# Packing 77-key heads into 128-wide blocks in two cross-attentions

### Which function is being tuned?

```python
x = x + xattn0(layernorm(x), ctx)      # 8 heads
x = x + moe0(layernorm(x))
x = x + xattn1(layernorm(x), ctx)      # 16 heads
...
def xattn(x, context, Wq, Wk, Wv, Wo, bo):
    q, k, v = heads(x @ Wq), heads(context @ Wk), heads(context @ Wv)
    attn = softmax(einsum('bhid,bhjd->bhij', q, k) * scale)   # 128 x 77 for a head
    return einsum('bhij,bhjd->bhid', attn, v) @ Wo + bo
```

### What does the change do?

Heads' 77 keys are laid side by side without gaps and cut into blocks of 128 regardless of heads: 8 heads are 616 columns in 5 blocks, 16 heads are 1232 columns in 10 blocks, the rest of the last block being zero. Values are made like the keys, as (width x keys) for two sequences at a time with foldV as the stationary operand, kept transposed, and turned by TensorE in blocks of 128. The probabilities are transposed in the same blocks, and the sum over heads runs over blocks with 128 rows. The output bias goes into the first copy of values, divided by the number of heads in that copy, since each head's probabilities sum to one; the separate addition of the bias on VectorE goes. The values' copies are on ScalarE. The ring has four banks, and its order in a step is keys, turned values, new values, probabilities. The scores of 16 heads are made in three parts (6, 6 and 4 heads), those of 8 heads in two.

```diff
-            for i in range(2):
-                ins = pe.matmul(dst[:, 2 * i * S2:2 * (i + 1) * S2], foldT[:, (h + i) * P:(h + i + 1) * P],
+        def products(pe, fold_w, done, first_seq, dst, h, n_heads):
+
+            for i in range(n_heads):
+                ins = pe.matmul(dst[:, 2 * i * S2:2 * (i + 1) * S2], fold_w[:, (h + i) * P:(h + i + 1) * P],
                                 ctxT[:, ds(first_seq * S2, 2 * S2)], start=True, stop=True)
-            ins.then_inc(a.s.t_ps, 1)
+            ins.then_inc(done, 1)
...
+        def copy_values(act, a, q, src, h, n_heads):
+            dst, src = pair_of(values(a, q), h, n_heads), product_of(src, n_heads)
+            if h == 0:
+
+                nc.scalar.activation(dst, src, ACT.Identity, bias=ybias_n[:, a.layer:a.layer + 1])\
+                  .then_inc(a.s.vt_sb, 1)
+            else:
+                nc.scalar.copy(dst, src).then_inc(a.s.vt_sb, 1)
...
-        RING = (4, 5, 6)
+        RING = (3, 4, 5, 6)
...
                 if within(n, 1, NB + 1):
 
-                    pe.wait_ge(s.ctx, n)
-                    for c in range(C):
-                        ring_free(pe, a, n, 1, c)
-                        pe.matmul(ring(a, 1, c)[0:S2, :], ctx_b[:, 1 - u, 0:S2], foldV[:, c * BANK:(c + 1) * BANK],
-                                  start=True, stop=True).then_inc(s.v_ps, 1)
+                    pe.wait_ge(s.vt_sb, (n + u) * C)
+                    for c, (first, count) in enumerate(a.turn_chunks):
+                        ring_free(pe, a, n, "r", c)
+                        for i in range(count):
+                            ins = pe.transpose(ring(a, "r", c)[:, i * P:(i + 1) * P],
+                                               a.vt[:, was // 2, was % 2, (first + i) * P:(first + i + 1) * P],
+                                               ident[:, :])
+                        ins.then_inc(s.v_ps, 1)
+                if within(n, 0, NB - 2):
+
+                    for c, (h, k) in enumerate(a.product_chunks):
+                        ring_free(pe, a, n, "v", c)
+                        products(pe, foldV, s.vt_ps, n + 2 - u, ring(a, "v", c), u * a.heads // 2 + h, k)
+                if within(n, 1, NB + 1):
 
                     pe.wait_ge(s.probs, n)
-                    for c in range(C):
-                        ring_free(pe, a, n, 2, c)
-                        for i in range(4):
-                            h = 4 * c + i
-                            ins = pe.transpose(ring(a, 2, c)[0:S2, i * P:(i + 1) * P],
-                                               score[:, 1 - u, h * S2:(h + 1) * S2], ident[:, :])
+                    for c, (first, count) in enumerate(a.turn_chunks):
+                        ring_free(pe, a, n, "p", c)
+                        for i in range(count):
+                            ins = pe.transpose(ring(a, "p", c)[:, i * P:(i + 1) * P],
+                                               score[:, 1 - u, (first + i) * P:(first + i + 1) * P], ident[:, :])
                         ins.then_inc(s.pt_ps, 1)
...
-                    for h in range(a.heads):
-                        ins = pe.matmul(bank[7][:, 0:D], probsT[:, h * P:(h + 1) * P], vals[:, h * D:(h + 1) * D],
-                                        start=(h == 0), stop=(h == a.heads - 1))
-                    ins.then_inc(s.y_ps, 1)
+                    for c in range(C):
+                        add_up(n, c)
...
-                for c in range(C):
-                        dve.wait_ge(s.v_ps, (n - 1) * C + c + 1)
-                        dve.tensor_copy(vals[:, c * BANK:(c + 1) * BANK], ring(a, 1, c)[0:S2, :]).then_inc(s.v_sb, 1)
...
-                    dve.tensor_tensor(x, x, a.bias, ALU.add).then_inc(s.x, 1)
...
+        attn = [Attention(0, 0, 8, ((0, 4), (4, 4)), ((0, 2), (2, 2)), ((0, 3), (3, 2))),
+                Attention(1, 2, 16, ((0, 6), (6, 6), (12, 4)), ((0, 3), (3, 3), (6, 2)), ((0, 4), (4, 4), (8, 2)))]
```

More of the change, by code:

```diff
@@ L183, in __init__ @@
         self.bias = sem("bias")
+        self.ybias = sem("ybias")
         self.cleared = sem("cleared")
@@ L323, in build, with __init__ @@
         class Attention:
-            def __init__(self, layer, phase, heads):
+            def __init__(self, layer, phase, heads, score_chunks, product_chunks, turn_chunks):
                 self.layer, self.phase, self.heads = layer, phase, heads
-                self.chunks = heads // 4
+                self.chunks = len(score_chunks)
+                self.score_chunks, self.product_chunks, self.turn_chunks = score_chunks, product_chunks, turn_chunks
+                self.wide = sum(k for _, k in turn_chunks) * P
+                self.xt_chunk = next(c for c, (_, k) in enumerate(score_chunks) if k == 4)
                 self.load = (loads.attn0, loads.attn1)[layer]
                 o = 0 if layer else 7168
+                vt = raw[:, o:o + 4 * self.wide] if layer else raw[:, 7168:7168 + 4 * self.wide]
+                self.vt = vt.rearrange("p (q t n) -> p q t n", q=2, t=2)
+                self.vt_pads = vt.rearrange("p (m n) -> p m n", m=4)[:, :, heads * S2:self.wide]
                 self.wqT = raw[0:HD, o:o + heads * D].rearrange("p (h d) -> p h d", h=heads)
@@ L359, in build, with values @@
-        vals = work[0:S2, 1232:3280]
-        probsT = work[0:S2, 3280:5328]
-        RING = (4, 5, 6)
+        def values(a, q):
+            return a.vt[:, q, :, 0:a.heads * S2].rearrange("p t (h j) -> p t h j", h=a.heads)
+        def products(pe, fold_w, done, first_seq, dst, h, n_heads):
+            for i in range(n_heads):
+                ins = pe.matmul(dst[:, 2 * i * S2:2 * (i + 1) * S2], fold_w[:, (h + i) * P:(h + i + 1) * P],
+                                ctxT[:, ds(first_seq * S2, 2 * S2)], start=True, stop=True)
+            ins.then_inc(done, 1)
@@ new lines, in pair_of, with product_of, copy_keys @@
+        def pair_of(dst, h, n_heads):
+            return dst[:, :, h:h + n_heads, :].rearrange("p t h j -> p h t j")
+        def product_of(src, n_heads):
+            return src[:, 0:2 * n_heads * S2].rearrange("p (h t j) -> p h t j", h=n_heads, t=2)
+        def copy_keys(act, a, q, src, h, n_heads):
+            nc.scalar.copy(pair_of(keys(a, q), h, n_heads), product_of(src, n_heads)).then_inc(a.s.t_sb, 1)
+        def copy_values(act, a, q, src, h, n_heads):
[5 more added lines that the diff above has]
+                nc.scalar.copy(dst, src).then_inc(a.s.vt_sb, 1)
@@ L363, in ring, with ring_place @@
+        vals = work[:, 0:1280]
+        probsT = work[:, 1280:2560]
+        RING = (3, 4, 5, 6)
+        def ring_place(a, kind, c):
+            return "krvp".index(kind) * a.chunks + c
         def ring(a, kind, c):
-            return bank[RING[(kind * a.chunks + c) % 3]]
+            return bank[RING[ring_place(a, kind, c) % 4]]
         def ring_free(pe, a, n, kind, c):
[L370 to L379, removed]
+            s, C = a.s, a.chunks
+            places = {ring_place(a, k, i): (k, i) for k in "rkpv" for i in range(C)}
+            m, i = n, ring_place(a, kind, c) - 4
+            while True:
+                if i < 0:
+                    m, i = m - 1, i + 4 * C
+                if isinstance(m, int) and m < 0:
+                    return
+                was, c0 = places[i]
+                if within(m, 1, NB + 1) if was in "rp" else within(m, 0, NB - 2):
+                    break
+                i -= 4
@@ L381, in attn_fold_pe @@
+            done = {"r": s.v_sb, "k": s.t_sb, "p": s.pt_sb, "v": s.vt_sb}[was]
+            at_least(pe, done, (m + (-1 if was in "rp" else 2)) * C + c0 + 1)
         def attn_fold_pe(pe, a):
-            s = a.fold_s
-            pe.wait_ge(a.load, 16 * 4)
+            s, F = a.fold_s, a.heads // 4
+            pe.wait_ge(a.load, 16 * 5)
             pe.wait_ge(const.ready, 3)
-            for j in range(2 * a.chunks):
+            for j in range(2 * F):
                 if j >= 3:
@@ L393, in attn_fold_pe @@
                 ins.then_inc(s.fold_ps, 1)
-            pe.wait_ge(s.fold_sb, 2 * a.chunks)
+            pe.wait_ge(s.fold_sb, 2 * F)
         def attn_fold_act(act, a):
-            for j in range(2 * a.chunks):
+            F = a.heads // 4
+            for j in range(2 * F):
                 act.wait_ge(a.fold_s.fold_ps, j + 1)
-                c = j % a.chunks
-                dst = foldT if j < a.chunks else foldV
+                c = j % F
+                dst = foldT if j < F else foldV
                 nc.scalar.copy(dst[:, c * BANK:(c + 1) * BANK], bank[FOLD[a.layer][j % 3]][0:DC, :])\
@@ L410, in attn_pe @@
             pe.wait_ge(loads.ctx, 16)
-            for c in range(2 * C):
-                at_least(pe, s.t_sb, c - 2)
-                key_products(pe, a, 0, bank[RING[c % 3]], 2 * c)
-            pe.wait_ge(s.t_sb, 2 * C)
+            for j in range(2 * C):
+                h, k = a.product_chunks[j % C]
+                h += (j // C) * a.heads // 2
+                at_least(pe, s.t_sb, j - 1)
```

(120 more changed lines are left out.)

34 lines of the change are left out of this document (13 added, 21 removed).

### What did one profiled run look like?

The page is one execution under the profiler, slowest core; times in us unless marked ns, Lnnn a source line. Parts: engine busy times, 40 slices in busy tenths (PEclk is TensorE's granted clock), DMA queues, the critical chain, the costliest instruction groups (busy, mean ns, idle before and its releaser), DMA issues.

```text
span 1795.1 us, 27106 instructions
## 1 busy us (share of the span) xinstructions
PE 1428.8 (80%) x7871; PEld 1058.4 (59%) x7872; DVE 1056.6 (59%) x2890; ACT 628.6 (35%) x1341; POOL 374.7 (21%) x605
## 2 busy tenths in 40 slices
PE   7999963049979999999995899775099873777679
PEld 5777753027757777777765666554066642555545
DVE  4888874000038888888886366676223234777653
ACT  3444421014424444444432233342033332444331
POOL 1111122730022222222202000112700073222120
PEclk9999976569989999999995699895599955788879
DMA  8000010113310000000003000001111110000001
GB/s 224 18 0 0 0 36 16 53 60 106 100 30 10 12 9 12 9 9 12 9 4 147 1 9 9 0 4 38 51 33 41 37 36 12 1 0 0 1 1 47
DMA packets 56146, 53.64 MB, mean 30 GB/s; under 512 B 12363, under 2 KB 46459, under 8 KB 55355
## 3 DMA queue, kind: packets, MB, share of 16 engines
q1 hardware_dynamic: 49947, 40.35, 7.5%
q0 software_dynamic: 6144, 12.60, 2.4%
HBM read 33.58 MB, written 19.33 MB: 29 GB/s over the span
## 4 chain that ended last, share of the span: by engine, by line
PE 64%; DVE 11%; issue 10%; POOL 10%; ACT 2%; DVEq 1%; DMA 1%; POOLq 1%; SPq 0%; ACTq 0%
PE bank L461 9%; PE bank L435 9%; PE bank L351 6%; PE bank L452 5%; POOL slots_x L1528 5%; PE bank L443 5%; PE bank L1807 4%; PE bank L1351 4%; PE bank L1698 3%; PE bank L1708 3%; PE bank L1359 3%; PE bank L1825 2%; PE bank L1208 2%; DVE sb_X L1940 2%; POOL sb_xall L1541 1%
## 5 line engine op out<-in xcount | busy, mean ns | idle before, releaser
L461 PEld LDWEIGHTS bank<-sb_work 77*128 77x128 f32 x1536 | 179.4, 192 | 13.0 <-issue 7.5
L461 PE MATMUL bank<-sb_work 77*128 77x128 f32 x1536 | 182.4, 275 | 1.5 <-issue 1.5
L435 PE MATMUL bank<-sb_fold,sb_ctx_b 96*77 96x512 f32 x384 | 177.1, 596 | 1.9 <-DVE sb_work L569 1.9
L492 ACT COPY sb_work<-bank 77x512 f32<-77x512 f32 x192 | 99.6, 585 | 177.2 <-PE bank L443 177.2
L569 DVE COPY sb_work<-bank 77x512 f32<-77x512 f32 x192 | 130.9, 686 | 36.5 <-PE bank L435 31.6
L307 POOL TENSOR_TENSOR sb_ve<-sb_mv,sb_epss 128x1 f32<-128x1 f32 (+1 forms) x104 | 20.4, 196 | 608.3 <-DVE sb_mv L302 608.2
L1756 DVE TENSOR_TENSOR sb_silu<-bank,sb_work 128x512 f32<-128x512 f32 x16 | 11.1, 691 | 199.6 <-PE bank L1708 199.6
L497 ACT ACTIVATE sb_score<-sb_score 128x308 f32<-128x308 f32 x192 | 88.3, 460 | 113.9 <-DVE sb_score L581 113.9
L351 PE MATMUL bank<-sb_ctxT,sb_fold 96*128 (+1 forms) x768 | 115.8, 302 | 9.2 <-POOLq L275 8.5
L443 PEld LDWEIGHTS bank<-sb_ident,sb_score 128*77 128x77 f32 x768 | 89.1, 148 | 43.7 <-issue 34.6
L351 PEld LDWEIGHTS bank<-sb_ctxT,sb_fold 96*128 96x128 f32 x768 | 107.8, 197 | 10.5 <-POOLq L275 8.7
(11 more groups left out here) (244 smaller groups left out, 2771.6 us busy)
## 6 DMA issues: line engine op xcount, KB each, us to landing
slots_x<-sb_w SPq DMA_DIRECT2D x4, 1024.0 KB, 16.4
sb_w<-in_L_w SPq DMA_DIRECT2D x16, 256.0 KB, 3.0
sb_score<-slots_x SPq DMA_DIRECT2D x16, 256.0 KB, 2.8
slots_y<-sb_silu SPq DMA_DIRECT2D x16, 256.0 KB, 2.3
sb_raw<-in_L_w SPq DMA_DIRECT2D x1, 4096.0 KB, 12.9
sb_score<-slots_x SPq DMA_DIRECT2D x39, 64.0 KB, 1.8
slots_y<-sb_silu SPq DMA_DIRECT2D x39, 64.0 KB, 1.5
sb_fold<-in_L_w SPq DMA_DIRECT2D x1, 2048.0 KB, 18.2
```

Source lines behind the costliest of these rows:

```text
L435: pe.matmul(ring(a, 1, c)[0:S2, :], ctx_b[:, 1 - u, 0:S2], foldV[:, c * BANK:(c + 1) * BANK], start=True, stop=True).then_inc(s.v_ps, 1)
L461: ins = pe.matmul(bank[7][:, 0:D], probsT[:, h * P:(h + 1) * P], vals[:, h * D:(h + 1) * D], start=(h == 0), stop=(h == a.heads - 1))
L492: nc.scalar.copy(probsT[:, c * BANK:(c + 1) * BANK], ring(a, 2, c)[0:S2, :]).then_inc(s.pt_sb, 1)
```

### How fast was the old version?

| | |
|---|---|
| time, median of 3 runs (lowest, highest) | 1802.37 us (1797.05, 1803.44) |
| span of the profiled execution | 1795.1 us |
| TensorE, VectorE, ScalarE busy, whole span | 80%, 59%, 35% |
| window 40 to 200 us (first attention): TensorE, VectorE, ScalarE busy, granted clock | 159.93, 141.99, 71.93 us, 1.00 |
| window 700 to 900 us (second attention): the same | 200.00, 172.51, 88.58 us, 1.00 |
| window 240 to 280 us (behind the first attention): TensorE busy, granted clock | 23.15 of 40 us, 0.56 |
| first attention, one step (start of the sum over heads to the next, 119.89 to 126.61) | 6.72 us |
| second attention, one step (700.46 to 713.62) | 13.16 us |
| copies of ScalarE: 128x308 out of PSUM, 77x512 out of PSUM; exponential of 128x308 | 418, 585; 460 ns |
| copy of values on VectorE, 77x512 | 686 ns |

### What did the forecast say?

The prediction took TensorE to bound both attentions. Savings of 56 us in the second and 11 in the first, less about 3 for longer prologues, made about 64 us less: 1738 us, range 1715 to 1765.

### What happened to the run time?

Run time went down by 2.6%.

| | before | after |
|---|---|---|
| time, median of 4 runs (lowest, highest) | 1799.71 us (1794.05, 1803.44) | 1753.26 us (1751.25, 1755.94) |
| ratio after to before, 95% interval | | 0.9741 (0.9713 to 0.9769) |
| span of the profiled execution | 1795.1 us | 1750.9 us |
| TensorE, VectorE, ScalarE busy, whole span | 80%, 59%, 35% | 77%, 51%, 41% |
| mean step, first attention | 6.79 us | 6.30 us |

The kernel became 46 us faster; 64 were forecast. A mean step is taken from the first to the last of the 32 transposes of x, divided by 31. In the timeline these are 20.26 to 230.73 us and 525.86 to 926.67 us before, 44.46 to 239.63 us and 534.42 to 883.88 us after.

A forecast was written before the change was run, and what follows sets the result against it.

The forecast's parts named there:

- TensorE's work in a step of the second attention 10.97 us, a new wait of about 0.4 for the normalised x, step 11.4: Second attention: TensorE's step falls from 13.16 us to 10.97 plus a 0.4 wait; 1.76 less, 56 us in 32 steps.
- The first attention gains only 0.36 us a step: First attention: transpose of x to next scores falls from 3.80 to 3.44 us; 11 us in 32 steps.
- The values' new form is worth almost nothing to TensorE: Second attention: eight value products (2.10 us) and 10 transposes (1.18) take 3.28 us for 3.43.
- ScalarE, with about 8 us in a step of the second attention, copies behind TensorE: Second attention: ScalarE gains two kinds of copies, about 8 us per 11.4 us step; four-bank ring lets them run behind TensorE.
- The longer prologues cost about 3 us: The longer prologues were to cost about 3 us of the gain.
- The way to the other side: First attention: 0.7 us idle per step halves TensorE's clock, 5.6 us work becomes 11, about 1890 us; slower had chance 0.04.
- The forecast's 67 us from the steps less 3: Both attentions: 56 us from the second and 11 from the first, less about 3 for prologues; about 64 us less.

### Why was the prediction right on the steps and short by a wait at the start?

The main cause of the 46 us: packing 77-key heads into 128-wide blocks takes TensorE's work out of every step (in the second attention 6 of 16 transposes and 6 of 16 products of the sum), while the value copies and the bias leave VectorE, which would otherwise have become the limit of the second attention. The mean step fell from 12.93 to 11.27 us in the second and from 6.79 to 6.30 us in the first attention, 67 us over both; a wait of 19.8 us before the first step took back almost a third of it. With the smaller number of blocks alone (the other heads left out of the output), the kernel gained 32 us; with the value copies moved to ScalarE alone, the mean steps fell by 0.03 us at most; with both it gained 52 us, 41 of them in the steps. The other 25 us of the steps came with the values' new form, the four-bank ring and the rest of the change, which no run separates.

- *TensorE's work in a step of the second attention 10.97 us, a new wait of about 0.4 for the normalised x, step 11.4.* Right: 11.33 us with a wait of 0.32. The sum over 10 blocks with 128 rows takes as long for each as one with 77 rows did: 20 instructions (two for each product) are listed with 2.39 us and 32 with 3.73, 0.12 us each. The Trainium skill, "TensorE: Matmul & The Clock Gate", section "Step-by-step: what each phase is for", says that a matmul's throughput goes by the columns that stream through. The trace agrees: 128 columns took 0.12 us with 77 rows and with 128.
- *The first attention gains only 0.36 us a step, since the transpose of x already follows the normalised x.* The mechanism is right: 6.35 us in the step shown, predicted 6.36, with an idle 0.68 us. By mean steps the gain was 0.49 us here and 1.66 in the second attention where 1.76 were forecast; the two errors nearly cancel in the sum of 67 us. With the normalised x made 0.9 us earlier there the changed kernel took 1733.1 us and the mean step was 5.66.
- *The values' new form is worth almost nothing to TensorE (3.43 against 3.28 us).* The size holds (3.19 measured), yet the conclusion was too narrow: it came with copies taken from VectorE and with a four-bank ring. Fewer blocks with the old values and copies still on VectorE left the mean step at 12.11 us, and with the copies on ScalarE at 11.84, against 11.27 in the changed kernel. In one step of the kernel with both edits the ten transposes of probabilities took 1.50 us instead of 1.10, as they waited for one of its three banks; this share is read from rows, not from a run with the ring alone.
- *ScalarE, with about 8 us in a step of the second attention, copies behind TensorE.* Right: from 700 to 850 us it is busy 100.21 of 150 us, 7.6 in a step of 11.33, and in the steps of both attentions TensorE's waits are for VectorE.
- *The longer prologues cost about 3 us.* This is the step that failed. They cost 4.4 and 3.4 us, and the forecast had no term for a wait in them: ahead of the first step TensorE stood another 19.8 us, because the first attention waited for the loads of the second, its weights and its bias, of which the last is issued at 28.6 us and lands at 38.9. With each attention waiting for its own bias alone the changed kernel took 1736.3 us instead of 1753.3, and the first transpose of x moved from 44.5 to 23.9 us; 5.6 of these 20.6 us were lost again because that kernel scaled the second bias only behind the first normalised x of the second attention.
- *The way to the other side: the new idle time in each step of the first attention takes TensorE's clock to half.* It did not happen: with TensorE busy 36.15 of 40 us the granted clock was 1.00 in the first attention (120 to 160 us).

The forecast's 67 us from the steps less 3 were 67 from the steps and about 8 from shorter last steps (those behind the last transpose of x), less 19.8 of waiting, 7.8 of longer prologues and small differences in phases that the change does not touch.

### What carries over to other kernels?

When a change adds a small operand, look where its load stands in the issuing queue, what its semaphore counts besides, and who waits for it: waiting for a 0.5 KB bias of a later layer, counted on one semaphore with that layer's weights, held the first layer for 20 us here, almost a third of what the change gained in its steps. Where the wait is moved, look at what the new place stands behind. Before counting on less work for the busiest engine, write down the second limit (the next engine's work and the chain that ends in its first wait); a cut pays in full only down to it. Moving the value copies changed the second attention's step by 0.03 us alone and by 0.27 on top of the cut. Packing contraction rows to the full 128 is a gain where steps cost by columns.

### What was not expected of the hardware?

- Fewer blocks and value copies on ScalarE were not additive: 0.82 and 0.03 us of the second attention's mean step alone, 1.09 together.
- The stretch from the last transpose of x in the first attention to the first in the second took 294.8 us in the changed kernel and 302.0 in the one where each attention waits for its own bias alone. The later scaling of the second bias accounts for 5.6 us of this; for the other 1.6 the runs show no cause.
- With TensorE idle some 0.68 us in each step of 6.35, its granted clock stayed at full speed (1.00 of 2.4 GHz) through the first attention, while from 240 to 280 us, where TensorE is busy 25.16 of 40 us, it was 0.61 on average. Windows of the trace after (length, then busy us and instructions of TensorE, its weight loads, VectorE, ScalarE and GpSimd, then the granted clock, DMA share and GB/s):

```profile
120.00:160.00 40.00, 36.15 (x261) 33.25 (x261) 28.08 (x78) 26.56 (x70) 4.45 (x12) 1.00 0.00 0
...
240.00:280.00 40.00, 25.16 (x131) 23.35 (x129) 24.79 (x116) 12.77 (x27) 10.06 (x19) 0.61 0.13 40
```
